# A fused decoder layer on one core: the opening and last attention round reordered, and identity transposes at five places

**Profiler page.** The page is one execution under the profiler, slowest core; times in us unless marked ns, Lnnn a source line. Parts: engine busy times, 40 slices in busy tenths (PEclk is TensorE's granted clock), DMA queues, the critical chain, the costliest instruction groups (busy, mean ns, idle before and its releaser), DMA issues. The chain is left out here.

```text
span 2261.1 us, 38329 instructions
## 1 busy us (share of the span) xinstructions
PE 2165.3 (96%) x13214; PEld 1912.6 (85%) x13214; DVE 1389.7 (61%) x2535; ACT 992.0 (44%) x2080; POOL 481.9 (21%) x471
## 2 busy tenths in 40 slices
PE   5999999999999999999788999999999999999998
PEld 4888888888888878888576779999999999999997
DVE  5666675556555566666567746326666666666466
ACT  3444454445444444444462231215666656656111
POOL 1222222222222223322214302710000000000551
PEclk9999999999999999999899999999999999999999
DMA  5333232213321221121344443846888888888675
GB/s 223 96 119 102 76 111 93 74 38 111 112 64 48 74 93 58 56 74 56 109 123 142 158 159 123 315 159 215 272 284 272 271 283 274 269 281 273 210 244 192
DMA packets 195650, 356.43 MB, mean 158 GB/s; under 512 B 9856, under 2 KB 129792, under 8 KB 185728
## 3 DMA queue, kind: packets, MB, share of 16 engines
q1 hardware_dynamic: 185344, 322.01, 43.4%
q0 software_dynamic: 10240, 33.56, 4.3%
HBM read 255.92 MB, written 91.23 MB: 154 GB/s over the span
## 5 line engine op out<-in xcount | busy, mean ns | idle before, releaser
L80 PE MATMUL attn_bank<-weights_w,weights_xt 128*128 128x512 f32 x768 | 309.2, 403 | 14.4 <-DVE attn_qk L725 5.0
L81 PE MATMUL attn_bank<-weights_w,weights_xt 128*128 128x512 f32 x768 | 303.5, 395 | 0.0
L82 PE MATMUL attn_bank<-weights_w,weights_xt 128*128 128x512 f32 x768 | 303.0, 395 | 0.0
L955 POOL TENSOR_TENSOR attn_rms<-attn_sums,all_neg_half 128x4 f32<-128x4 f32 x128 | 135.7, 1060 | 740.2 <-DVE attn_sums L721 740.2
L609 ACT ACTIVATE attn_probs<-attn_bank,attn_neg_max 128x256 f32<-128x256 f32 x256 | 119.1, 470 | 300.8 <-DVE attn_neg_max L744 300.8
L80 PE MATMUL moe_up<-all_wide,moe_u_w 128*128 (+1 forms) x736 | 210.3, 286 | 0.5 <-DVE moe_u_w L2459 0.5
L2256 POOL DMA_INDIRECT all_rows<-slot_out,moe_slot x64 | 67.7, 1058 | 670.8 <-DMA slot_out<-all_y 612.8
L82 PE MATMUL moe_gate<-all_wide,moe_g_w 128*128 (+1 forms) x736 | 208.8, 284 | 0.0
L81 PE MATMUL moe_gate<-all_wide,moe_g_w 128*128 (+1 forms) x736 | 208.6, 283 | 0.0
L80 PE MATMUL moe_gate<-all_wide,moe_g_w 128*128 (+1 forms) x736 | 208.4, 283 | 0.0
L82 PE MATMUL moe_up<-all_wide,moe_u_w 128*128 (+1 forms) x736 | 207.6, 282 | 0.0
(11 more groups left out here) (333 smaller groups left out, 5690.4 us busy)
## 6 DMA issues: line engine op xcount, KB each, us to landing
moe_d_raw<-in_w_down SPq DMA_DIRECT2D x48, 768.0 KB, 6.0
all_raw<-in_w_gate SPq DMA_DIRECT2D x48, 704.0 KB, 5.4
moe_u_raw<-in_w_up SPq DMA_DIRECT2D x48, 704.0 KB, 4.8
all_wide<-xt_scratch SPq DMA_DIRECT2D x32, 1024.0 KB, 5.8
weights_xt<-xt_scratch SPq DMA_DIRECT2D x31, 1024.0 KB, 6.3
slot_rows<-attn_zeros SPq DMA_DIRECT2D x24, 1024.0 KB, 8.4
moe_x_rows<-slot_rows SPq DMA_DIRECT2D x32, 512.0 KB, 5.7
slot_out<-all_y SPq DMA_DIRECT2D x32, 512.0 KB, 6.7
```

What stands on the lines that cost most here:

```text
L80: nc.tensor.matmul(out, a_hi, b_lo, start=start, stop=False)
L81: nc.tensor.matmul(out, a_lo, b_hi, start=False, stop=False)
L82: return nc.tensor.matmul(out, a_hi, b_hi, start=False, stop=stop)
L955: nc.gpsimd.tensor_tensor(rms[:, n, :], sums[:, n, :], neg_half[:, 0:HG], ALU.pow).then_inc(rms_ready, 1)
```

**Old kernel.**

| what | before |
|---|---|
| median of three runs | 2267.37 us (2267.35 to 2268.94) |
| the profiled execution: time, span | 2263.03 us, 2261.1 us |
| TensorE matmul busy | 2165.3 us, 96% of the span |
| VectorE, ScalarE, GpSimd busy | 61%, 44%, 21% |
| mean granted TensorE clock | 0.991 |
| load of one sequence's transposed tokens (`weights_xt<-xt_scratch`) | 6.3 us from issue to landing |

**Task.**

```python
x = x + attention(layernorm(x), wq, wk, wv, wo, q_scale, k_scale)   # 8 x 256 tokens, 512 wide, 16 heads of 128
x = x + retention(layernorm(x), ctx, Wh, wg, wo, gamma, beta)       # 4 heads, decay masks, gated output
x = x + moe(layernorm(x), router, w_gate, w_up, w_down, shared)     # 16 experts, 4 per token, and a shared one
return x
```

**Change tried.** In the opening, the first query and key weights are split in quarters rather than whole, three quarters of the key weights' low part by GpSimd, and TensorE waits for a quarter at a time. The loads, squares, sums and scalings of the opening take another order, and the split of the output weights moves into round 0. In the last head group, the layer norm's statistics of a sequence are taken one round later, those of the last sequence in the retention's block. `keep_busy` puts transposes of the identity, whose results nobody reads, at five places: 14 and 12 in the last attention round, 14 at the start and 16 at the end of the retention heads, and 22 at the end of the mixing stage.

```diff
+def keep_busy(nc, bank, ident, count):
+
+    for _ in range(count):
+        nc.tensor.transpose(bank[:, 0:P], ident[:, :], ident[:, :])
...
             first()
-            body(0, 0, 0, ln="all")
+            body(0, 0, 0, refill="o", ln="all")
...
                 body(g * B + B, 0, g + 1, refill="o")
-            if between is not None:
-                between()
             with eng.Fori(1, B - 1) as b:
...
+            load_first_x(0)
+            for c in range(2):
+                sp.dma_start(w_raw[:, c, :], wqkv[0, c, :, :]).then_inc(raw_first[c], 16)
+            load_first_x(1)
+            load_raw(-1, 2)
-            load_raw(-1, 2)
+            load_first_x(2)
             load_raw(-1, 3)
...
             load_raw(0, 0)
-            load_raw(0, 1)
                 clear(b)
+            load_raw(0, 1)
...
                 for e in range(EC):
+                    if isinstance(j, int) and j == 0 and n == 0:
+                        pe.wait_ge(wq_first, e + 1)
+                    if isinstance(j, int) and j == 0 and n == 1:
+                        if e < EC - 1:
+                            pe.wait_ge(wk_first, e + 1)
+                        else:
+                            pe.wait_ge(wk_last, 1)
...
             def final_body(i, k):
                 score(i, 0)
                 score(i, 1)
+                pe.wait_ge(v_ready, 2 * i + 2)
+                keep_busy(nc, end_bank[1], ident, 14)
                 flip_probs(i, 0)
...
                 weigh(i, 3)
                 output_part(i, 3)
+                keep_busy(nc, oT_bank, ident, 12)
...
@@ -551,14 +571,15 @@
             def first():
                 first_flip(0)
                 first_flip(1)
+                pe.wait_ge(first_lo, 1)
+                project(0, 0)
+                project(0, 1)
                 pe.wait_ge(first_lo, 2)
-                for n in range(6):
-                    if n < 2:
-                        pe.wait_ge(w_first, n + 1)
+                project(0, 2)
+                first_flip(2)
+                first_flip(3)
+                for n in range(3, 6):
                     project(0, n)
-                    if n == 0:
-                        first_flip(2)
-                        first_flip(3)
                 pe.wait_ge(first_lo, 4)
                 flip(0)
...
                 nc.scalar.preload_act_table(ACT.Exp)
+                def first_weights(c):
+                    act.wait_ge(raw_first[c], 16)
+                    for q in range(QUARTERS):
+                        part = slice(q * HG * D, (q + 1) * HG * D)
+                        nc.scalar.activation(w[:, c, HI, part], w_raw[:, c, part], ACT.Copy).then_inc(w_first_hi, 1)
+
+                first_weights(0)
                 first_high(0)
                 first_high(1)
-                for c in range(2):
-                    act.wait_ge(raw_first[c], 16)
-                    nc.scalar.activation(w[:, c, HI, :], w_raw[:, c, :], ACT.Copy).then_inc(w_first_hi, 1)
+                first_weights(1)
...
+                square(0, 0)
+                square(0, 1)
+                for q in range(QUARTERS):
+                    split_hi(-1, 2, q)
+                square(0, 2)
                 first_high(2)
                 first_high(3)
-                act.wait_ge(ones_ready, 1)
+                square(0, 3)
                 act.wait_ge(scale_ready, 1)
-                for n in range(QK):
-                    square(0, n)
-                    if n == 1:
-                        for q in range(QUARTERS):
-                            split_hi(-1, 2, q)
                 v_high(0, 0)
                 v_high(0, 1)
                 for u in range(HG):
                     qkT_high(0, u)
-                for q in range(QUARTERS):
-                    split_hi(-1, 3, q)
                 act.wait_ge(first_kept, 32)
...
                 maxima(i, 0)
+                if last:
+                    final_stats(i - 1, b - 1)
...
                 add_output(i, b, 0, out_bank if more else end_bank)
                 add_output(i, b, 1, out_bank if more else end_bank)
-                if last:
-                    final_stats(i, b)
...
-            def first_split(c):
-                dve.wait_ge(w_first_hi, c + 1)
-                nc.vector.tensor_tensor(w[:, c, LO, :], w_raw[:, c, :], w[:, c, HI, :],
-                                        ALU.subtract).then_inc(w_first, 1)
+            def first_split(c, q, done):
+                dve.wait_ge(w_first_hi, QUARTERS * c + q + 1)
+                part = slice(q * HG * D, (q + 1) * HG * D)
+                nc.vector.tensor_tensor(w[:, c, LO, part], w_raw[:, c, part], w[:, c, HI, part],
+                                        ALU.subtract).then_inc(done, 1)
 
...
             def first():
 
+                nc.vector.memset(squares[:, :, :, D:D + 1], RMS_EPS * D).then_inc(ones_ready, 1)
+                dve.sem_inc(added, AHEAD)
+                first_stats(0)
                 first_moments(0)
                 first_normal(0)
                 first_normal(1)
+                first_split(0, 0, wq_first)
+                first_split(0, 1, wq_first)
                 first_low(0)
+                first_split(0, 2, wq_first)
                 first_low(1)
-                first_split(0)
+                first_split(0, 3, wq_first)
+                first_split(1, 3, wk_last)
+                first_stats(1)
+                dve.wait_ge(ones_ready, 1)
+                sum_squares(0, 0)
                 first_moments(1)
+                scale_rows(0, 0)
                 first_normal(2)
                 first_normal(3)
-                first_split(1)
+                sum_squares(0, 1)
+                split_lo(-1, 2, 0)
+                split_lo(-1, 2, 1)
+                scale_rows(0, 1)
+                split_lo(-1, 2, 2)
+                sum_squares(0, 2)
+                split_lo(-1, 2, 3)
                 first_low(2)
+                scale_rows(0, 2)
                 first_low(3)
+                sum_squares(0, 3)
+                first_stats(2)
+                scale_rows(0, 3)
                 first_moments(2)
-                nc.vector.memset(squares[:, :, :, D:D + 1], RMS_EPS * D).then_inc(ones_ready, 1)
                 dve.wait_ge(scales_loaded, 32)
 
                 nc.vector.tensor_scalar(scale[:, :], scale_in[:, 0:1], scale_in[:, 1:2], float(D), ALU.mult,
                                         ALU.mult).then_inc(scale_ready, 1)
-                dve.sem_inc(added, AHEAD)
-                dve.wait_ge(ones_ready, 1)
-                dve.wait_ge(first_rstd, READY)
-                for n in range(QK):
-                    sum_squares(0, n)
-                    scale_rows(0, n)
-                    if n == 1:
-                        for q in range(QUARTERS):
-                            split_lo(-1, 2, q)
                 v_low(0, 0)
                 v_low(0, 1)
                 for u in range(HG):
                     qkT_low(0, u)
-                for q in range(QUARTERS):
-                    split_lo(-1, 3, q)
-
-            rounds(dve, first, body, lambda: final_stats((G - 1) * B, 0))
-            dve.wait_ge(stats_made, NT)
+                dve.wait_ge(first_rstd, READY)
+
+            rounds(dve, first, body)
+            dve.wait_ge(stats_made, 2 * (B - 1))
+            dve.wait_ge(added, 2 * ROUNDS + AHEAD)
...
+                first_deviation(0)
+                for q in range(QUARTERS - 1):
+                    part = slice(q * HG * D, (q + 1) * HG * D)
+                    pool.wait_ge(w_first_hi, QUARTERS + q + 1)
+                    nc.gpsimd.tensor_tensor(w[:, 1, LO, part], w_raw[:, 1, part], w[:, 1, HI, part],
+                                            ALU.subtract).then_inc(wk_first, 1)
+                inverse_rms(0, 0)
+                first_deviation(1)
+                for n in range(1, QK):
                     inverse_rms(0, n)
+                first_deviation(2)
...
                 def first():
+                    keep_busy(nc, bank[7], ident, 14)
                     keys(0, 0)
...
                     output(h, False)
+                    keep_busy(nc, bank[2], ident, 16)
...
                 def first():
                     split_head_w(0)
+                    for t in range(2 * KEPT, NT):
+                        nc.vector.bn_stats(stats[:, t, :], x[:, t, :]).then_inc(x_stats_made, 1)
+                    dve.wait_ge(x_stats_made, 2)
                     moments_from_stats(nc, dve, stats[:, 2 * KEPT:NT, :], ln_mean[:, :], ln_half[:, :], ln_var[:, :],
                                        LN_EPS, ln_step, 0, ln_var_ready)
                     ln_normalise()
...
                 route_logits(NB - 1, 0, 2 * P)
                 route_logits(NB - 1, 2 * P, 4 * P)
+                keep_busy(nc, ln_bank[0], ident, 22)
```

More of the change, by code:

```diff
@@ L223, in attention @@
         w_first_hi = s.sem("w_first_hi")
-        w_first = s.sem("w_first")
+        wq_first = s.sem("wq_first")
+        wk_first = s.sem("wk_first")
```

(23 more changed lines are left out.)

**After the run.** New time over old: 0.9951, so close to no change.

The kernel after takes 2256.93 us (median of six runs, 2256.08 to 2258.88) beside 2267.57 us before (2267.31 to 2270.48): a ratio of 0.9951, with a 95% interval of 0.9939 to 0.9964. That is 10.6 us less. The profiled execution after has a span of 2254.5 us, 6.6 us less than the one before; that one (2263.03 us) ran some 4 us under the timed runs of its own kernel, so differences between the two traces are read stage by stage, not as the whole gain.

A forecast was written before the change was run, and what follows sets the result against it. TensorE was taken to bound the kernel overall, but to idle in the opening and at stage seams. Terms 8 - 1 + 2.3 + 1.3 + 1.3 + 0.5, about 12.5 us, gave 2254.5 us, range 2248.5 to 2261.

The forecast's parts named there:

- The opening: At the kernel's start: quartered weight splits and an earlier scaling chain start projections sooner, gaining 8 us (6 to 10).
- The split of the output weights moved into round 0: In round 0: taking on the split of the output weights costs 1 us.
- The last round's clock: In the last attention round: transposes in TensorE's idle time regain 2.3 of 2.9 us lost to a low clock.
- The layer norm's statistics moved out of the last round's end: At the last round's end: the last sequence's statistics leaving it give about 1.3 us.
- The mixing stage's clock: After the idle time at the mixing stage's start: 1.3 of 1.7 us lost to a low clock comes back.
- The experts' start: At the seam into the experts, where other engines end last: a gain of 0.5 us.
- The strongest way to slower: Stalls cancel the opening's gain and all 78 transposes, 9.4 us, exposed at seams: 2277 us; 0.04 for slower by over 0.2%.

**Why the prediction was right, and which terms were not.**

The forecast was 2254.5 us with a range of 2248.5 to 2261; measured were 2256.93 us, ratio 0.9951 (0.9939 to 0.9964). **The main cause of the gain is the opening.** With the opening's edits alone the kernel took 2258.46 us beside 2269.55 (ratio 0.9957, 0.9941 to 0.9974), and with everything but the opening 2266.17 us (0.9990, 0.9980 to 1.0000). That the total came within 2.4 us of the forecast is in part luck: the opening and the moved layer norm statistics gave some 2.5 us more than was counted, and three other terms (the last round's clock, the mixing stage, the experts' start) some 4 us less. (The terms as written add up to 12.4 us; the forecast lies 12.9 us under the 2267.37 us before.)

- *The opening, counted at 8 us.* Mechanism and steps held: the first projection was put near 13 us and came at 12.31; the third was put near 21 us and came at 20.54, where it had been 29.38. The term was too small: round 0's scores start 9.56 us earlier. What it left out is the clock: behind the 4.02 us wait the third projection had taken 5.21 us at a granted clock of 0.51, and with the wait at 0.66 us it takes 2.82 us at 1.00; 1.03 us of this go to token transposes that now stand behind it. Idle time was expected to stay at the fourth projection; it is 0.43 us.
- *What in the opening does it.* Mostly the order in which the engines take their work. With the squares, sums and scalings of the first projections put back behind the token work on all engines, but the weights still split in quarters and early, the scores began at 42.91 us, between 36.40 and 45.96, and the kernel took 2265.43 us (0.9985, 0.9974 to 0.9996). So the order is worth 6.5 of the 9.6 us and the early first projection 3.1, measured in this one sequence. The clock's share belongs to the early start: the third projection ran at 1.00 with the old order as well, behind a wait of 2.40 us. GpSimd's share of the split was not tried alone. The forecast gave both as reasons and did not weigh them.
- *The split of the output weights moved into round 0, charged 1 us.* The lead falls from 9.56 us at round 0's first score to 8.74 us at its fifth projection (68.79 before, 60.05 after), near the charge. The move was not tried alone.
- *The last round's clock, counted at 2.3 us.* The mechanism, transposes in the idle time that keep the clock up, is there, and the term is smaller. From the first softmax transposes to the last output matmul it takes 15.74 us with the transposes and 17.0 to 17.5 us without: 1.3 to 1.8 us. With a full clock the stage waits for VectorE instead, 0.70 us in one place where it had not.
- *The layer norm's statistics moved out of the last round's end, counted at 1.3 us.* Too small: the handover to the retention heads shortens by 1.1 us (4.95 to 3.83 us without transposes), and the last round's softmax starts 1.2 us sooner as well (5.23 to 4.06 us, also without transposes). The forecast had only the first. The 26 transposes put around this handover take 0.3 us of it back (4.12 us with them).
- *The mixing stage's clock, counted at 1.3 us.* This step failed. The 16 transposes ahead of the stage keep the clock at 1.00 at the stage's start, but the low stretch comes a little later, at 1204 us after 1.89 us idle; from the first gate matmul to the last routing matmul the stage takes 122.07 us, 122.15 before and 122.15 with only the 14 transposes of the last attention round's softmax kept. Over seven profiles it is 122.1 to 123.7 us, with the 16 and without.
- *The experts' start, counted at 0.5 us gained by the 22 transposes ahead of it.* This step failed with the wrong sign: the time from the last routing matmul to the experts' first transposes grew from 3.63 to 4.96 us. It is back at 3.63 us when these 22 and all others but the first 14 are left out. The experts start when the mixing stage's last stores have landed, and these land 4.8 us after issue instead of 3.5. From there to the end of the kernel nothing is regained that stands out: 931.7 to 933.9 us in three profiles with the 22, 933.0 to 934.1 us in four without.
- *Not in the sum: the retention heads.* Between their first and last matmul they took 102.33 us in the profile after and 96.67 before, because the clock was low in other places (a mean of 0.90 beside 0.96). In the profiles with the whole new opening this was 100.0 to 103.0 us, in those with the old opening or the old scaling order 96.4 to 98.4. Whether that is a phase of the clock that follows the earlier arrival, or chance of one execution each, was not settled. With the opening alone the timed gain is 11.1 us (5.9 to 13.4 by the interval), which leaves little room for a steady loss of that size, and the profiled execution before, at 2263.03 us, was among the fastest of its kernel.

The strongest way to slower, a stalled opening and 9.4 us of exposed transposes, did not come: once it has started, TensorE's waits in the opening after are all under 0.7 us, and the transposes lie mostly in idle time. As a whole they bring nothing that can be measured: without all 78 the kernel took 2254.99 us beside 2269.55 (0.9941, 0.9925 to 0.9958), with only the first 14 it took 2253.78 us beside 2267.27 (0.9936, 0.9915 to 0.9958). The intervals of these and of the whole change overlap, so that dropping any group is faster is not shown.

**What to carry to other kernels.**

Where a stage has no other work to hide behind, look first at the order of the queues that feed TensorE, on every engine of the chain: here a chain of square, sum, root and scaling, 0.6 + 0.7 + 1.0 + 0.7 us, that stood behind work due later cost 6.5 us, twice what the later start cost (3.1 us). Count the clock behind a wait as well: after the 4.02 us wait the next projection took 2.4 us longer than it takes now. Filler work for the clock is judged stage by stage: it paid 1.3 to 1.8 us where TensorE itself was the limit behind the idle time, and nothing where the low stretch only moved on (122.07 us beside 122.15 in the mixing stage). An idle gap is not free to fill even when the engine is done in time: look at what else the stage's end waits for (here the landing of its last stores, 1.3 us later).

**What the runs showed of the hardware that was not expected.**

Added instructions went together with later stores here. In the three kernels with all 78 transposes, 22 of them at the end of the mixing stage, one load of instructions (0.02 MB) falls beside that stage's last stores, which land in 4.8 to 5.0 us after issue; in the four kernels without the 22 no load falls there and they land in 3.5. The Trainium skill ("Runtime: NRT & Kernel Launch", Instruction fetch mechanics) has an engine fetch its program in blocks over a DMA queue of its own, at a cost that is mostly hidden; the trace shows the load, and 1.3 us between two stages go with it. That the load delays the stores by sharing one of the 16 DMA engines with them is likely: the stores end in a tail of 1.3 us at 16 to 25 GB/s, about a sixteenth of the 340 before, and the load's packet took some 1.5 us of one engine. It was not isolated.

The same idle time does not always cost the clock: after 2.83 us idle ahead of the retention heads' last outputs it was 1.00 in one execution (the kernel before) and 0.50 in another (after). The runs of the kernel before alone spread from 2262.71 to 2273.25 us, as much as the whole gain of the change; the fastest had a mean granted clock of 0.991, the slowest 0.985.
